# Message scatter groups in two interleaved chains that wait for the group directly ahead only where their dst intervals meet, and no GpSimd scaling in the last stage

**Profile.** How to read it: one execution, slowest core, us unless ns; L and a number is a source line. 1 busy time by engine, 2 the same in 40 slices (tenths; PEclk the granted TensorE clock), 3 DMA queues, 4 the chain that set the end, 5 groups by cost and what they waited for, 6 DMA issues and landing times.

```text
span 1423.2 us, 25482 instructions
## 1 busy us (share of the span) xinstructions
PE 1186.1 (83%) x7315; PEld 934.8 (66%) x7315; DVE 1041.9 (73%) x4053; ACT 788.7 (55%) x1826; POOL 993.4 (70%) x821
## 2 busy tenths in 40 slices
PE   6987699999998588999899457888886699999991
PEld 5775477777875466777777336666665577777761
DVE  8997376776776466777787247888885499999982
ACT  0000366766676256666666225555553498999981
POOL 6777578787886777888888677777775644554454
PEclk9999899999999799999999669999999799999996
DMA  7999967777767678888897634444431799999993
GB/s 272 406 417 410 371 131 161 158 155 149 158 131 173 166 179 201 228 205 226 209 227 186 134 89 120 132 127 134 127 115 40 188 312 304 304 306 310 297 254 78
DMA packets 216254, 295.12 MB, mean 207 GB/s; under 512 B 24678, under 2 KB 140948, under 8 KB 212532
## 3 DMA queue, kind: packets, MB, share of 16 engines
q1 hardware_dynamic: 155924, 234.03, 49.0%
q0 software_dynamic: 60192, 59.46, 25.1%
HBM read 136.46 MB, written 156.94 MB: 206 GB/s over the span
## 4 chain that ended last, share of the span: by engine, by line
POOL 36%; issue 22%; PE 15%; DMA 14%; SPq 7%; DVE 3%; ACT 2%; POOLq 0%; ACTq 0%; DVEq 0%
POOL sums_a_a L565 12%; POOL sums_a L574 9%; SPq L349 6%; POOL a_dst L539 5%; POOL table_y L624 5%; PE bU L1243 4%; PE bY L1221 4%; POOL x_dst L547 4%; DMA sums_a<-x_src,dst_i 4%; DMA xt<-in_x 3%; DMA sums_a_a<-U,to_a 2%; POOL x_src L531 2%; PE bH L1207 2%; PE bH L1213 2%; DMA a_dst<-sums_a_a,unit_i 2%
## 5 line engine op out<-in xcount | busy, mean ns | idle before, releaser
L565 POOL DMA_INDIRECT sums_a_a<-U,to_a x198 | 328.0, 1656 | 100.1 <-issue 51.5
L667 ACT ACTIVATE yd<-yd,nm,rs 128x128 f32<-128x128 f32 (+1 forms) x676 | 278.8, 481 | 2.2 <-DVE nm L885 2.2
L574 POOL DMA_INDIRECT sums_a<-x_src,dst_i x99 | 156.7, 1583 | 141.8 <-DMA sums_a<-x_src,dst_i 121.3
L1243 PE MATMUL bU<-V,S 128*128 128x128 f32 x1188 | 150.7, 282 | 33.9 <-ACT V L718 33.9
L1243 PEld LDWEIGHTS bU<-V,S 128*128 128x128 f32 x1188 | 141.9, 196 | 53.2 <-ACT V L718 53.2
L863 DVE BATCH_NORM_STATS2 st<-yd 128x6 f32<-128x128 f32 (+1 forms) x782 | 169.9, 280 | 3.4
L1221 PE MATMUL bY<-wos,x1T 128*128 128x128 f32 (+1 forms) x782 | 155.1, 281 | 1.5 <-DVE yd L854 1.0
L1221 PE MATMUL bY<-wos,x2T 128*128 128x128 f32 (+1 forms) x782 | 155.0, 281 | 0.0
L1221 PEld LDWEIGHTS bY<-wos,x1T 128*128 128x128 f32 (+1 forms) x782 | 127.6, 197 | 35.6 <-issue 34.9
L1207 PE MATMUL bH<-xT,w1s 128*128 128x512 f32 (+1 forms) x196 | 105.4, 620 | 43.7 <-ACT xT L653 42.8
L879 DVE RECIPROCAL rs<-sd 128x4 f32<-128x4 f32 (+1 forms) x196 | 33.8, 172 | 126.5 <-ACT sd L658 126.5
(11 more groups left out here) (129 smaller groups left out, 2667.0 us busy)
## 6 DMA issues: line engine op xcount, KB each, us to landing
sums_a_a<-x_src SPq DMA_DIRECT2D x28, 1848.0 KB, 48.7
xt<-in_x SPq DMA_DIRECT2D x97, 256.0 KB, 4.6
table_y<-yd SPq DMA_DIRECT2D x97, 256.0 KB, 2.5
xt<-table_y SPq DMA_DIRECT2D x97, 256.0 KB, 4.0
x_dst<-sums_a SPq DMA_DIRECT2D x97, 256.0 KB, 3.9
out<-yd SPq DMA_DIRECT2D x97, 256.0 KB, 3.7
sums_a<-zeros SPq DMA_DIRECT2D x29, 768.0 KB, 6.0
rb<-src_as_float SPq DMA_DIRECT2D x66, 192.0 KB, 4.1
```

What stands on the lines that cost most here:

```text
L565: pool.indirect_dma_start(out=C_units, out_offset=rows_of(index, W * s.k + c), in_=UU[s.slot][:, c, :], in_offset=None, compute_op=ALU.add ...
L574: pool.indirect_dma_start(out=A2, out_offset=rows_of(to_a2, W * s.k + c), in_=x_src[:, W * s.k + c, :], in_offset=None, compute_op=ALU.add ...
L667: ins = nc.scalar.activation(y[0:p, q, :], y[0:p, q, :], ACT.Identity, scale=rs[g.slot][0:p, q:q + 1], bias=nm[g.slot][0:p, q:q + 1])
L1243: ins = mm(bU[:, a * width:(a + 1) * width], S[s.slot][:, b, a * P:(a + 1) * P], rows, start=(b == 0), stop=(b == W - 1))
```

**Starting point.**

| what | value |
|---|---|
| time, median of three | 1431.13 us (1430.56 to 1431.88) |
| profiled execution: its own time, its span | 1425.04 us, 1423.2 us |
| busy over the span: PE, DVE, ACT, POOL | 83%, 73%, 55%, 70% |
| chain that ended last, POOL share | 36% |
| sums_a<-x_src,dst_i (message scatters), POOL | 99 instructions, 156.7 us busy, 141.8 us idle before them |
| fills of the two tables: sums_a_a<-x_src | 28 issues of 1848 KB, 48.7 us to landing |

**Reference program.**

```python
edge_index = jnp.stack([src, dst])
x = _layernorm(x + _L0_gnn_ref(x, edge_index, ...))   # two rounds of mean aggregation, two products, one output product
# second layer, with x the first layer's output:
msg = relu(x[src] + edge_attr)
agg = segment_sum(msg, dst, num_segments=50000)
h = (1.0 + eps) * x + agg
x = _layernorm(x + (relu(h @ W1 + b1) @ W2 + b2))
```

**Modification.** The scatters of the messages go in a new order of the groups (`ORDER`), alternately into two chains, each with its own semaphore and its own spare rows. A group waits for the groups before it in its own chain, and for the group directly ahead in the other chain only if the intervals from smallest to largest `dst` meet; otherwise it waits for the one before that. Which waits apply is computed in the prologue. For this the `dst` row of each group is loaded by its own DMA, 33 in place of one. A tile's load waits on both chains. `HELPED = NG` lets VectorE scale one part of every tile, so that GpSimd scales none.

```diff
-    HELPED = 90
+    HELPED = NG
+    ORDER = [G - 1 - i for b in range(0, G - 3, 5) for i in (b, b + 2, b + 4, b + 1, b + 3)] + [2, 0, 1]
+    EVEN, ODD = slice(0, G - G // 2), slice(32, 32 + G // 2)
...
             for k in range(L):
                 load_rb(0, edge(k))
-            sp.dma_start(dst_groups[:, :], rb_dst).then_inc(groups_in_sb, 16)
+            sp.wait_ge(dMost, 1)
+            for n, e in enumerate(ORDER):
+                row = (EVEN, ODD)[n % 2].start + n // 2
+                sp.dma_start(dst_groups[row:row + 1, :], rb_dst[e:e + 1]).then_inc(groups_in_sb, 16)
             for n in range(4, CHUNKS):
                 zeros_a(n)
...
-                needed = sp.value_load(need_row[0:1, g.k:g.k + 1], min_val=16 * W, max_val=16 * T)
+                needed, needed_odd = (sp.value_load(need_row[n][0:1, g.k:g.k + 1], min_val=16 * W,
+                                                    max_val=16 * W * (G - G // 2)) for n in range(2))
                 sp.wait_ge(a2_added, needed)
+                stand_alone(sp)
+                sp.wait_ge(a2_added_odd, needed_odd)
...
-            def add_messages(s):
-
+            def add_messages(n):
+
+                s = edge(ORDER[n])
+                landed, other = (a2_added, a2_added_odd) if n % 2 == 0 else (a2_added_odd, a2_added)
                 sums_ready(2, s)
-                if s.k < G - 1:
-                    pool.wait_ge(a2_added, 16 * W * (G - 1 - s.k))
+                if n >= 2:
+                    pool.wait_ge(landed, 16 * W * (n // 2))
+                if n in (1, 2):
+                    pool.wait_ge(other, 16 * W)
+                if n > 2:
+                    q = (n - 1) // 2 + (G // 2 if n % 2 == 0 else 0)
+                    pool.wait_ge(other, pool.value_load(chain_row[0:1, q:q + 1], min_val=16 * W, max_val=16 * W * (G // 2)))
+                    stand_alone(pool)
                 for c in range(W):
                     pool.indirect_dma_start(out=A2, out_offset=rows_of(to_a2, W * s.k + c), in_=x_src[:, W * s.k + c, :],
-                                            in_offset=None, compute_op=ALU.add).then_inc(a2_added, 16)
+                                            in_offset=None, compute_op=ALU.add).then_inc(landed, 16)
...
-            for k in reversed(range(G)):
-                add_messages(edge(k))
+            pool.wait_ge(dChain, 1)
+            for n in range(G):
+                add_messages(n)
...
+            def shift_odd(t, by, done):
+
+                for e in ORDER[1::2]:
+                    ins = v.tensor_scalar(t[:, e, :], t[:, e, :], by, None, ALU.add)
+                ins.then_inc(done, 1)
```

More of the change, by code:

```diff
@@ L108, in gnn @@
     NT = -(-(N + (W + 1) * P) // P) * P
+    SHIFT = (W + 1) * P
+    NTA = NT + SHIFT
     U = D + 4
@@ L117, in gnn @@
     SRC_LATER = 4
-    HELPED = 90
+    HELPED = NG
+    ORDER = [G - 1 - i for b in range(0, G - 3, 5) for i in (b, b + 2, b + 4, b + 1, b + 3)] + [2, 0, 1]
+    EVEN, ODD = slice(0, G - G // 2), slice(32, 32 + G // 2)
+    assert sorted(ORDER) == list(range(G)) and G % 2 == 1 and G - G // 2 <= 32
     FJ = 4 * NG
@@ L125, in gnn @@
     C = nc.dram_tensor("sums_a0_a1", (NT, 2 * U), F32).ap()
-    A2 = nc.dram_tensor("sums_a2", (NT, D), F32).ap()
+    A2 = nc.dram_tensor("sums_a2", (NTA, D), F32).ap()
     Y = nc.dram_tensor("table_y", (NT, D), F32).ap()
-    NEED = nc.dram_tensor("a2_adds_needed", (P,), I32).ap()
+    NEED = nc.dram_tensor("a2_adds_needed", (2, P), I32).ap()
     SRCROWS = nc.dram_tensor("src_as_float", (T, P), F32).ap()
@@ L134, in gnn @@
     A2_filled = A2[0:P * FJ].rearrange("(p j) d -> p j d", p=P)
-    A2_rest = A2[P * FJ:NT].rearrange("(j p) d -> p j d", p=P)
+    A2_rest = A2[P * FJ:NTA].rearrange("(j p) d -> p j d", p=P)
     def groups(t, full, j):
@@ L222, in gnn @@
         four = [part(x_dst, 4 * D * n, (4, D)) for n in range(RO)]
[L223 to L227, removed]
+        KP = ODD.stop
+        dst_groups, bounds_f, reached = S[0][0:KP, 0, :], S[1][0:KP, 0, 0:P], S[2][0:KP, 0, 0:P]
+        hi, lo, meets = S[3][0:1, 0, 0:KP], S[3][0:1, 1, 0:KP], S[3][0:1, 2, 0:4 * (G // 2)]
+        steps_f = S[4][0:1, 0, 0:G // 2]
+        bounds_i = sb("bounds_i", [KP, P], I32)
+        spare_steps = to_a0[0:1, 0:G // 2]
+        weight_i, weight = sb("weight_i", [KP, 1], I32), sb("weight", [KP, 1])
+        ends, need_f, need_i = sb("ends", [KP, 2]), sb("need_f", [P, 2]), sb("need_i", [P, 2], I32)
+        need_row = [bounds_i[0:1, :], rows_i[0][0:1, :]]
+        chain_row = rows_i[1][0:1, 0:2 * (G // 2)]
         xT, x2T = (sb(n, [P, 4 * P]) for n in ("xT", "x2T"))
@@ L240, in gnn @@
         xs_got = sems("xs_got")
-        a2_added, need_out, need_in, groups_in_sb, bounds_ok, dMost, dReach, pReach, dNeed, dBound = (sem(n) for n in (
-            "a2_added", "need_out", "need_in", "groups_in_sb", "bounds_ok", "dMost", "dReach", "pReach", "dNeed", "dBound"))
-        dC, dCe, pC2, dC2, oNd = (sem(n) for n in ("dC", "dCe", "pC2", "dC2", "oNd"))
+        a2_added, need_out, need_in, dChain, steps_ok, groups_in_sb, bounds_ok, dMost, dReach, pReach, dNeed, dBound = (sem(n) for n in (
+            "a2_added", "need_out", "need_in", "dChain", "steps_ok", "groups_in_sb", "bounds_ok", "dMost", "dReach", "pReach", "dNeed", "dBound"))
+        dOdd, dC, dCe, pC2, dC2, oNd, a2_added_odd = (sem(n) for n in ("dOdd", "dC", "dCe", "pC2", "dC2", "oNd", "a2_added_odd"))
         w_in, idx_in, rows_out, fill_a, fill_a2 = (
@@ L297, in between, with summed_tiles @@
             return [dense(PRE + DENSE0 + n) for n in range(MID)]
+        def summed_tiles(g):
+            return dims(g)[1] - (1 if g.k < HELPED else 0)
         def bank_m(n, k):
@@ L366, in _ @@
             sp.dma_start(C_rest, zeros[:, 0:2 * U].unsqueeze(1).broadcast_to([P, NT // P - FJ, 2 * U])).then_inc(fill_a, 16)
-            sp.dma_start(A2_rest, zeros[:, 0:D].unsqueeze(1).broadcast_to([P, NT // P - FJ, D])).then_inc(fill_a2, 16)
+            sp.dma_start(A2_rest, zeros[:, 0:D].unsqueeze(1).broadcast_to([P, NTA // P - FJ, D])).then_inc(fill_a2, 16)
             sp.wait_ge(rows_out, 32)
@@ L409, in _ @@
                     sp.wait_ge(dNeed, 1)
-                    sp.dma_start(NEED.rearrange("(p o) -> p o", o=1), need_i[:, :]).then_inc(need_out, 16)
-                    sp.wait_ge(need_out, 16)
-                    sp.dma_start(need_row, NEED.rearrange("(o p) -> o p", o=1)).then_inc(need_in, 16)
+                    for n in range(2):
+                        sp.dma_start(NEED[n].rearrange("(p o) -> p o", o=1), need_i[:, n:n + 1]).then_inc(need_out, 16)
+                    sp.wait_ge(need_out, 32)
+                    for n in range(2):
+                        sp.dma_start(need_row[n], NEED[n].rearrange("(o p) -> o p", o=1)).then_inc(need_in, 16)
             def load_ea(d):
@@ L444, in _ @@
                 step2(edge(k))
-            sp.wait_ge(need_in, 16)
+            sp.wait_ge(need_in, 32)
             for n in range(R):
@@ L495, in _ @@
                 step3(last(k))
-            sp.wait_ge(a2_added, 16 * T)
+            sp.wait_ge(a2_added, 16 * W * (G - G // 2))
+            sp.wait_ge(a2_added_odd, 16 * W * (G // 2))
             for n in range(RO):
@@ L508, in _ @@
             nc.gpsimd.iota(bounds_i[:, :], [[-4 * P, P]], base=4 * P * FULL, channel_multiplier=0).then_inc(bounds_ok, 1)
-            nc.gpsimd.iota(weight_i[:, :], [[0, 1]], base=16 * W * G, channel_multiplier=-16 * W).then_inc(bounds_ok, 1)
+            for a, b in ((0, 32), (32, KP)):
+                pool.wait_ge(bounds_ok, 1 if a == 0 else 2)
+                nc.gpsimd.iota(weight_i[a:b, :], [[0, 1]], base=16 * W, channel_multiplier=16 * W).then_inc(bounds_ok, 1)
+            pool.wait_ge(bounds_ok, 3)
+            nc.gpsimd.iota(spare_steps[:, :], [[16 * W, G // 2]], base=0, channel_multiplier=0).then_inc(spare_ok, 1)
+            pool.wait_ge(spare_ok, 1)
             nc.gpsimd.iota(spare_i[:, :], [[P, W]], base=N, channel_multiplier=1).then_inc(spare_ok, 1)
@@ L825, in _ @@
             v.memset(x_dst[:, :, D:U], 1.0).then_inc(v_ok, 1)
+            v.memset(dst_groups[:, :], -1.0).then_inc(dMost, 1)
             dve.wait_ge(idx_in, 64)
@@ L828, in _ @@
                 v.tensor_copy(rows_f[n], rows_i[n][:, :]).then_inc(dve_c, 1)
-            dve.wait_ge(spare_ok, 1)
+            dve.wait_ge(spare_ok, 2)
             v.tensor_copy(spare[:, :], spare_i[:, :]).then_inc(dve_c, 1)
@@ L841, in _ @@
             dve.wait_ge(dve_c, 7)
-            dve.wait_ge(bounds_ok, 2)
+            dve.wait_ge(bounds_ok, 3)
             v.tensor_copy(bounds_f[:, :], bounds_i[:, :])
+            v.tensor_copy(steps_f, spare_steps[:, :])
             v.tensor_copy(weight[:, :], weight_i[:, :]).then_inc(dBound, 1)
@@ L935, in count_earlier @@
                 ins.then_inc(dCount, 1)
+            def shift_odd(t, by, done):
+                for e in ORDER[1::2]:
+                    ins = v.tensor_scalar(t[:, e, :], t[:, e, :], by, None, ALU.add)
```

(53 more changed lines are left out.)

**Outcome.** Change in run time: +2.3%.

| | before | after |
|---|---|---|
| median (range) | 1430.85 us (1424.54 to 1431.88, 4 runs) | 1462.19 us (1460.20 to 1467.07, 4 runs) |
| profiled execution: time, span | 1425.04, 1423.2 us | 1461.69, 1460.0 us |
| last message scatter issued (trace) | 1397.8 us | 1312.9 us |
| last tile reaches VectorE (trace) | 1403.9 us | 1445.3 us |

The ratio is 1.0234, with a 95% interval of 1.0195 to 1.0272: the change makes the kernel slower. The scatters end 85 us earlier, as intended, and the last tile comes 41 us later. (The traced execution of before is one of the faster ones, 6 us under the median, so the two spans differ by more than the medians.)

A forecast was written before the change was run, and what follows sets the result against it. The prediction took TensorE to bound most of the last stage. Its terms, -19 (last tile) + 12 (stage start) - 4 (clock and drain) + 6 (row loads) = -5 us, gave 1426 us, with a range of 1413 to 1440 us.

The forecast's parts named there:

- TensorE as the limit of the last stage: Most of the last stage: TensorE busy 238.04 of 240 us, tiles following at 2.73 us, only the last waiting for scatters.
- The scatters end some 80 us earlier and the last tile's 18.95 us are saved: End of the last stage: two chains hide most landing waits, so the last tile follows at 2.73 us.
- 12 us lost at the start of the stage: Start of the last stage: second highest group lands fourth, first three groups run one behind the other; 12 us lost.
- 4 us back from a warm clock and a tighter drain: End of the last stage: perhaps 4 of the 12 us lost at its start come back.
- 6 us for the 33 row loads: Prologue, SyncE's queue: row loads ahead of 24 large fills take 15 us, partly covered, so 6 us counted.
- Strongest way to slower, 1440 us: Row loads' 15 us reach the end, fourth tile 15 us late, denser scatters; chance of slower by over 0.2%: 0.29.

**Why the change made the kernel slower, and the prediction wrong.**

**Main cause: SyncE, the engine that issues each tile's loads and store, became the limit of the last stage in place of TensorE, because it now loads a second count into a register for each tile.** With two chains each tile's load waits on two counts. One turn of SyncE's queue then takes 3.2 us (median 3.21 between 1150 and 1380 us), where TensorE needs 2.73 us a tile. From 1200 to 1300 us the queue waited for a finished tile for 22.3 us before and 0.2 us after. The 92 tiles after the first few took 290.9 us in place of 257.2, +33.7 us. With the second count as a constant, and all else of the change in place, they took 258.8 us and the kernel 1426.93 us in place of 1462.19 (ratio to before 0.9962 in place of 1.0234). So the loss goes when the second register load goes. With a second register load and wait added to the kernel before, a tile took 3.19 us in place of 2.80, so the slower pitch comes without two chains too. That kernel took 1440.64 us against 1432.87: a part of the 36 us is saved again there, as its last tile no longer waits for the scatters.

Point by point:

- The step that failed: the prediction had TensorE as the limit of the last stage, at 2.73 us a tile, and carried this pitch over unchanged. It is right for the kernel before and wrong for the kernel after, where the tiles came at 3.16 us. The diff shows a second register load in the function that issues each tile's load, and the sum put it at nothing, without a reason. It cost 32 us over the 92 tiles (290.9 against 258.8 us without it), more than any term of the sum. The queue's slack, a median of 0.69 us a turn ahead of the store of which 0.1 us never goes, was less than the second load added, about 0.9 us ahead of the load of `sums_a2`.
- The scatters end some 80 us earlier and the last tile's 18.95 us are saved: right. They ended 85 us earlier, and the last tile followed by 3.0 in place of 21.6 us, -18.6 us.
- 12 us lost at the start of the stage, because the second highest group is now fourth: the size was about right, 9.9 us, the reason only half. With one register load and the first groups in falling order again the fifth tile came 5.0 us earlier after the first scatter, and the kernel took 1421.37 us in place of 1426.93. The fifth tile was still 5.6 us later than in the kernel before. The trace puts that to the first tile, which came 16.7 us after the first scatter in place of 11.0 and waits for the first group of the second chain too. The prediction did not see this, and no run tried it alone.
- 4 us back from a warm clock and a tighter drain: right in size. 19.3 us from the last tile to the end became 14.7. The kernel before with two register loads, in which the last tile does not wait long either but GpSimd still scales, took 17.1 us there. So about half of it came without moving the scaling off GpSimd. The mean granted clock from 1403 us to the end was 0.67 before, and 0.88 in the last 20 us of after; no run separates the clock from the rest.
- 6 us for the 33 row loads: about right. They took 9.7 us of the queue and not 15; TensorE's wait at the front ended 7.7 us later with them alone, and the kernel before took 1437.00 us with them against 1432.87. But the last stage of after began 16.3 us later in the trace: 8.5 us from the front and 7.2 from the edge stage, where the sum had 6 in all. The cause of the 7.2 stays open, and a part may be variation: a kernel unchanged up to the last stage entered it 8.1 us later than the trace of before.
- Strongest way to slower, 1440 us, by row loads, a late fourth tile and denser scatters: it named the wrong resource. Without the second register load the first 52 tiles took 2.86 us each in place of 2.78, about 4 us, and all 92 only 1.6 us more.

Without the second register load the change is a small gain, about 5 us (the ratio's interval gives 2 to 8); the later start and the late first tiles eat most of the 23 us that the last tile and the drain give. That its 1426.93 us lie beside the forecast 1426 is in part chance: in its trace the last stage began 11.4 us later than in the trace of before, where the sum counted 6.

The Trainium skill ("Perfetto Trace Analysis", Optimizing DMA Performance) lists the issuing engine's sequencer among the things that can bind a DMA-bound kernel, and describes its track then as solid DMA slices. Here the slices fill only 0.38 + 0.32 + 0.38 = 1.08 us of a turn of 2.99 us, and the queue is the limit all the same: the register loads between them take time too, so the gaps have to be read.

**What to carry to other kernels.**

When a change adds an instruction that runs once per tile, cost the whole turn of the engine that runs it, also where it only issues DMAs: the time between two issues of the same line against the pitch of the bound engine. Register loads and waits show in no row of busy time, but the gap between the issues shows them, and the slack is the gap at the one place where the queue waits for work to finish, taken over many turns, as a single turn here showed 1.17 us where the median was 0.69. Splitting one counter in two gives everyone who waits on it a second count to fetch and, where each count asks for at least one producer as here, makes the first consumer wait for the first producer of both.

**What was not expected of the hardware.**

A register load in SyncE's stream is not small beside a turn of 2.73 us, and its time varies. The load's own instruction in after, from 1340 to 1400 us (ns: min/median/max, first and last start):

```profile
L478 SPq TENSOR_LOAD <-bounds_i x20: 275/748/961, 1342.1 to 1399.7; - x20
L478 SPq TENSOR_LOAD <-rows_i x19: 261/268/483, 1342.9 to 1397.3; - x19
```

and in the changed kernel with one load per tile, from 1340 to 1400 us:

```profile
L479 SPq TENSOR_LOAD <-bounds_i x22: 263/308/1012, 1340.2 to 1397.5; - x22
```

The gap between the issues of the two DMA loads, a median of 1.88 us with two register loads against 1.00 us with one (turns between 1150 and 1380 us), puts the second at about 0.9 us in all, though the short load itself took a median of 0.27 us in the rows above. What takes the rest was not separated. Small DMA issues, one row of 1536 bytes each, took 0.29 us in the queue, less than the 0.47 us of the small issue in the prologue of before.
